# Row-maximum tiles of a causal attention issued in pairs of opposite TensorE row halves

**Profiler page.** One profiled execution on the slowest core, in us unless ns is written; L12 is line 12 of the kernel. 1 busy time (PEld: TensorE's weight loads), 2 busy tenths in 40 slices (PEclk: granted clock), 3 DMA queues, 4 the chain that ended last, 5 costly groups with the idle time before them and its releaser, 6 DMA issues.

```text
span 891.2 us, 13288 instructions
## 1 busy us (share of the span) xinstructions
PE 821.2 (92%) x4876; PEld 582.3 (65%) x4876; DVE 538.9 (60%) x871; ACT 444.6 (50%) x585; POOL 343.6 (39%) x392
## 2 busy tenths in 40 slices
PE   0799998999989999898999999998899999999998
PEld 0578777877868778543443444432688888888886
DVE  5787888787635787965888888882471111112222
ACT  6876778776615332324687787879221111111110
POOL 5787888879931175610344453222110000000000
PEclk9899999999999999966999999999999999999999
DMA  7334334343438121313101110000202222224555
GB/s 193 125 141 140 144 142 165 149 160 119 189 131 301 47 71 54 102 37 96 29 11 37 38 38 23 16 3 1 95 1 95 95 95 98 96 100 151 200 198 195
DMA packets 38538, 91.85 MB, mean 103 GB/s; under 512 B 12478, under 2 KB 21438, under 8 KB 31308
## 3 DMA queue, kind: packets, MB, share of 16 engines
q1 hardware_dynamic: 38460, 91.01, 30.1%
q10 hardware_dynamic: 16, 0.01, 0.0%
HBM read 62.29 MB, written 28.45 MB: 102 GB/s over the span
## 4 chain that ended last, share of the span: by engine, by line
PE 61%; DVE 17%; ACT 8%; issue 7%; POOL 6%; DMA 1%; SPq 0%; DVEq 0%; POOLq 0%; ACTq 0%
PE ps L1417 7%; PE ps L1418 7%; PE ps L1419 7%; PE ps L1649 6%; DVE maxima L1244 6%; PE ps L1572 5%; PE ps L1437 4%; PE ps L1439 4%; PE ps L1438 4%; PE ps L1631 3%; ACT lines L891 3%; DVE ps L1100 2%; DVE ps L1096 2%; POOL w_scaled L715 2%; ACT probs L1022 1%
## 5 line engine op out<-in xcount | busy, mean ns | idle before, releaser
L1244 DVE TENSOR_REDUCE maxima<-ps 128x1 f32<-128x512 f32 (+3 forms) x320 | 183.3, 630 | 33.1 <-PE ps L1578 24.3
L1022 ACT ACTIVATE probs<-ps,qk_unscale 128x1024 f32<-128x1024 f32 (+1 forms) x192 | 164.5, 898 | 67.9 <-PE ps L1631 66.2
L1417 PE MATMUL ps<-xT_hi,wT 128*128 128x512 f32 x448 | 179.2, 400 | 9.7 <-DVE wT L1108 7.4
L1418 PE MATMUL ps<-xT_hi,wT 128*128 128x512 f32 x448 | 177.0, 395 | 0.0
L1419 PE MATMUL ps<-xT_lo,wT 128*128 128x512 f32 x448 | 177.0, 395 | 0.0
L1115 DVE TENSOR_TENSOR hid<-silu_g,ps 128x512 f32<-128x512 f32 (+1 forms) x56 | 38.3, 685 | 132.2 <-PE ps L1419 131.5
L1572 PE MATMUL ps<-stack_k,stack_q 48*128 48x512 f16 (+3 forms) x384 | 106.3, 344 | 6.2 <-DVE maxima L1244 4.7
L845 POOL TENSOR_SCALAR_AFFINE_SELECT probs<-probs 128x256 f32<-128x256 f32 x128 | 52.2, 409 | 153.3 <-ACT probs L1022 153.3
L1417 PEld LDWEIGHTS ps<-xT_hi,wT 128*128 128x128 f32 x448 | 85.7, 191 | 29.6 <-DVE wT L1108 10.1
L1419 PEld LDWEIGHTS ps<-xT_lo,wT 128*128 128x128 f32 x448 | 85.7, 191 | 18.4
L904 ACT ACTIVATE silu_g<-ps 128x512 f32<-128x512 f32 x56 | 33.0, 592 | 129.3 <-PE ps L1419 129.2
(11 more groups left out here) (138 smaller groups left out, 1376.0 us busy)
## 6 DMA issues: line engine op xcount, KB each, us to landing
wT<-weights_split SPq DMA_DIRECT2D x35, 1024.0 KB, 4.8
weights_split<-wT SPq DMA_DIRECT2D x21, 1024.0 KB, 3.9
codes<-in_L_ffn_gate_q SPq DMA_DIRECT2D x14, 256.0 KB, 3.0
codes<-in_L_ffn_up_q SPq DMA_DIRECT2D x14, 256.0 KB, 3.3
codes<-in_L_ffn_down_q SPq DMA_DIRECT2D x14, 256.0 KB, 3.0
raw_w<-in_L_attn_qkv_w SPq DMA_DIRECT2D x4, 768.0 KB, 6.0
stack_q<-qk_rows SPq DMA_DIRECT2D x42, 64.0 KB
stack_k<-qk_rows SPq DMA_DIRECT2D x42, 64.0 KB
```

The lines of the kernel that those rows point to most:

```text
L1022: act.activation(probs[step % 3][pair][:, :, c:HALF], ps[:, 2 * pair:2 * pair + 2, c:HALF], ACT.Exp, scale=qk_unscale[:, 1:2]).then_inc(ex ...
L1244: dve.tensor_reduce(maxima[:, c // BANK, st, heads[0]:heads[-1] + 1:2], ps[:, side_bank(item), 0:len(heads) * width].rearrange("p (j n) -> ...
L1417: pe.matmul(bank, w[0], xT_hi[:, kt, cols], start=kt == 0, stop=False)
L1418: pe.matmul(bank, w[1], xT_hi[:, kt, cols], start=False, stop=False)
```

**Timings so far.**

| | before |
|---|---|
| median of 3 runs | 892.52 us (888.47 to 892.65) |
| profiled execution: its own time / its span | 892.93 us / 891.2 us |
| TensorE (PE) busy | 821.2 us (92%) |
| VectorE (DVE) busy | 538.9 us (60%) |
| ScalarE (ACT) busy | 444.6 us (50%) |
| GpSimd (POOL) busy | 343.6 us (39%) |
| mean granted TensorE clock | 0.975 |

**Reference program.**

```python
x = x + 0.5 * ffn(layernorm(x))
x = x + attn(layernorm(x))      # below
x = x + 0.5 * ffn(layernorm(x))

def attn(h):                    # S = 1024, E = 512, H = 32, D = 16
    qkv = h @ qkv_w + qkv_b
    q, k, v = split(qkv)        # each to (s, H, D)
    q, k = rope(q, cos, sin), rope(k, cos, sin)
    scores = einsum('bqhd,bkhd->bhqk', q, k) / sqrt(D)
    scores = scores + (1.0 - causal) * MASK_VAL
    probs = softmax(scores)
    return einsum('bhqk,bkhd->bqhd', probs, v) @ out_w + out_b
```

**Modification.** The plan now places max tiles two by two, and a new function issues both tiles of a pair together: for each head of the tile, first the score matmuls of both tiles, then both first mask matmuls, then both second ones. The two tiles of a pair have the same rows and columns and heads of opposite row halves. A pair waits for both of its banks before its first matmul. Maxima tiles in the stage of the projections are still issued one by one. In group 0, at step 3, two pairs of group 1 now stand ahead of `max_rows` of the second half (one tile before), and at least six tiles of group 1 are placed in that step. The sum for the scale of q and k goes to PSUM bank 3 in place of bank 2, and the wait for its reduction goes with it.

```diff
--- before.py
+++ after.py
@@ -395,31 +395,38 @@
             for n in range(NPV):
                 side = []
                 if late and n < HT - 1:
-                    side += late[n * len(late) // (HT - 1):(n + 1) * len(late) // (HT - 1)]
+                    pairs = len(late) // 2
+                    a, b = 2 * (-(-n * pairs // (HT - 1))), 2 * (-(-(n + 1) * pairs // (HT - 1)))
+                    side += [late[i:i + 2] for i in range(a, b, 2)]
                 while k < len(work) and (sum(cost[:k]) * sum(columns) < sum(cost) * sum(columns[:n + 1])):
-                    side.append(work[k])
-                    k += 1
+                    side.append(work[k:k + 2])
+                    k += 2
                     if k == NMAX_LOW + 6:
-                        side.append(("max_rows", g + 1, 0))
-                if n == (0 if g > 0 else HT - 1):
-                    side.insert(1, ("max_rows", g, 1))
+                        side.append([("max_rows", g + 1, 0)])
+                if g == 0 and n == HT - 1:
+                    side += [work[i:i + 2] for i in range(k, 6, 2)]
+                    k = max(k, 6)
+                    side.insert(2, [("max_rows", g, 1)])
+                if g > 0 and n == 0:
+                    side.insert(1, [("max_rows", g, 1)])
                 if n == 1 and g > 0:
-                    side.insert(1, ("turn_ctx", g - 1, 1))
+                    side.insert(1, [("turn_ctx", g - 1, 1)])
                 if n == HT + 2:
-                    side.insert(1, ("turn_ctx", g, 0))
+                    side.insert(1, [("turn_ctx", g, 0)])
                 if g == GROUPS - 1 and n in (NPV - 4, NPV - 3):
-                    side.append(("out_turn", g, n - NPV + 4))
+                    side.append([("out_turn", g, n - NPV + 4)])
                 if g == GROUPS - 1 and n == NPV - 1:
-                    side.append(("out_proj", g, 0))
+                    side.append([("out_proj", g, 0)])
                 a, b = -(-len(side) // 3), -(-2 * len(side) // 3)
-                plan += [("score", g, n, 0)] + side[:a] + [("score", g, n, 1)] + side[a:b]
+                parts = [[item for block in part for item in block] for part in (side[:a], side[a:b], side[b:])]
+                plan += [("score", g, n, 0)] + parts[0] + [("score", g, n, 1)] + parts[1]
                 if n > 0:
                     plan.append(("pv", g, n - 1))
                 elif g > 0:
                     plan += [("pv", g - 1, NPV - 1), ("take_ctx", g - 1, 1)]
                 if n == HT:
                     plan.append(("take_ctx", g, 0))
-                plan += side[b:]
+                plan += parts[2]
             return plan
 
         ATTEND = [item for g in range(GROUPS) for item in group_plan(g)]
@@ -1256,7 +1263,7 @@
                 add_tile(1, 1, t)
                 if t == 0:
                     dve.wait_ge(squares_summed, 1)
-                    dve.tensor_reduce(norm_squared[:, 0:1], ps[:, 2, 0:KT + 1], AX.X, ALU.add).then_inc(norm_taken, 1)
+                    dve.tensor_reduce(norm_squared[:, 0:1], ps[:, 3, 0:KT + 1], AX.X, ALU.add).then_inc(norm_taken, 1)
                 dve.wait_ge(x_updated, ST - t)
                 dve.bn_stats(stats[:, st, :], xres[:, st, :]).then_inc(norm_stats, 1)
                 dve.wait_ge(norm_stats, 2 * ST - t)
@@ -1510,7 +1517,7 @@
                 if last:
                     kind, n = last[-1]
                     pe.wait_ge(qk_biased if kind == "qk" else v_taken, n + 1)
-                elif bank == 2:
+                elif bank == 3:
                     pe.wait_ge(norm_taken, 1)
                 elif bank >= 4:
                     pe.wait_ge(x_updated, ST)
@@ -1580,6 +1587,42 @@
                                         tile_position=(jj * SLOT, 0))
                 ins.then_inc(side_ready, 1)
 
+            def score_max_pair(g, n):
+
+                if n == 0:
+                    pe.wait_ge(stack_loaded[g % 3], 16 * (12 * (g // 3 + 1) + 2))
+                tiles = [(*MAX_TILES[n + b], side_bank(("max", g, n + b))) for b in range(2)]
+                for b in range(2):
+                    wait_side_bank(("max", g, n + b))
+                st, c, width = tiles[0][:3]
+                diagonal = c + width == (st + 1) * P
+                for h in range(len(tiles[0][3])):
+                    end = (h + 1) * width
+                    last = h == len(tiles[0][3]) - 1
+                    for _, _, _, heads, bank in tiles:
+                        jj, a = heads[h] % 2, heads[h] // 2
+                        rows = slice(jj * SLOT, jj * SLOT + KA)
+                        ins = pe.matmul(ps[:, bank, end - width:end], stack_q[g % 3][rows, a, st * P:(st + 1) * P],
+                                        stack_k[g % 3][rows, a, c:c + width], start=True, stop=not diagonal,
+                                        tile_position=(jj * SLOT, 0))
+                        if last and not diagonal:
+                            ins.then_inc(side_ready, 1)
+                    if not diagonal:
+                        continue
+                    for _, _, _, heads, bank in tiles:
+                        jj = heads[h] % 2
+                        half_rows = slice(jj * SLOT, jj * SLOT + SLOT)
+                        pe.matmul(ps[:, bank, end - P:end], ident_rows[half_rows, 0, :], mask_rows[half_rows, 0, :],
+                                  start=False, stop=False, tile_position=(jj * SLOT, 0))
+                    for _, _, _, heads, bank in tiles:
+                        jj = heads[h] % 2
+                        half_rows = slice(jj * SLOT, jj * SLOT + SLOT)
+                        ins = pe.matmul(ps[:, bank, end - SLOT:end], ident_rows[half_rows, 1, :],
+                                        mask_rows[half_rows, 1, SLOT:P], start=False, stop=True,
+                                        tile_position=(jj * SLOT, 0))
+                        if last:
+                            ins.then_inc(side_ready, 1)
+
             def turn_max_rows(g, half):
 
                 item = ("max_rows", g, half)
@@ -1594,7 +1637,7 @@
             pe.wait_ge(raw_split, KT)
             pe.wait_ge(squared, KT + 1)
             pe.wait_ge(const_set, 7)
-            pe.matmul(ps[:, 2, 0:KT + 1], all_ones[:, :], squares[:, :], start=True, stop=True).then_inc(squares_summed, 1)
+            pe.matmul(ps[:, 3, 0:KT + 1], all_ones[:, :], squares[:, :], start=True, stop=True).then_inc(squares_summed, 1)
             for kind, *at_item in QKV_PLAN:
                 if kind == "qk":
                     project_qk(at_item[0])
@@ -1608,8 +1651,8 @@
                     turn_max_rows(*at_item)
 
             for kind, g, *rest in ATTEND:
-                if kind == "max":
-                    score_max(g, rest[0])
+                if kind == "max" and rest[0] % 2 == 0:
+                    score_max_pair(g, rest[0])
                 if kind == "max_rows":
                     turn_max_rows(g, rest[0])
                 if kind == "score":
```

**Predicted.** No engine alone was taken to bound the attention, but a chain of waits across engines. From 892.5 us, 8.4 us (1.2 us a group over seven groups) and 1.5 us in group 0 leave 882.6 us; predicted 883 us, 80% range 873 to 892.

**Effect.** The kernel now needs 5.5% more time.

| | before | after |
|---|---|---|
| median | 892.59 us (888.47 to 896.09, 4 runs) | 940.69 us (935.39 to 948.17, 4 runs) |
| ratio to before | | 1.0547 (95% interval 1.0462 to 1.0632) |
| profiled execution: own time / span | 892.93 / 891.2 us | 940.38 / 938.3 us |
| TensorE busy | 821.2 us (92%) | 818.1 us (87%) |
| mean granted TensorE clock | 0.975 | 0.952 |

The kernel is 5.5% slower.

A forecast was written before the change was run, and what follows sets the result against it.

The forecast's parts named there:

- diagonal tiles don't run together unless they are issued in pairs: Max tiles' matmuls in the attention: masks keep diagonal tiles apart; issued in pairs they need about half of TensorE's time.
- 2 us of it would come off the chain of waits: Max tiles in the attention: pairing takes an estimated 2 us a group off the chain's 7.1 us.
- the max tiles' share of the chain: Max tiles' matmuls in the attention's chain of waits: 25.4% or 7.1 us a group, mostly in tiles that pairing helps.
- 43.8 us as TensorE's wait for banks: Attention: VectorE and TensorE wait for each other, and TensorE waits 43.8 us for banks.
- the wait for two banks of three gives back 0.8 us a group: Ahead of each pair in the attention: waiting for two free banks of three loses 0.8 us a group.
- strongest way to the other side: Wait for a second bank costs more than pairing saves: 0.2 us on 20 pairs, less 2 us, gives 906 us; slower 0.10.
- the six tiles around the first group's turn save 1.5 us: Group 0, idle times for max_rows (1.83 us) and the DMA (1.69 us): tiles of group 1 fill part, 1.5 us.
- bank 3 for bank 2 is worth nothing: The change from PSUM bank 2 to bank 3: no gain that the prediction could see.

**Why the prediction was wrong.**

The kernel was forecast 1% faster, at 883 us with a range of 873 to 892 us, and it took 940.7 us, 5.5% more. The main cause: two parts of the change each open idle time on TensorE in the attention, where TensorE, VectorE and ScalarE hand work to each other in a fixed order, and TensorE's clock then falls for stretches of it. A middle group went from 27.85 to 34.18 us, with TensorE idle 8.8 us of it in place of 1.6 us. Either part is enough by itself: the wait of a pair for two banks, alone, made the kernel 5.1% slower, and the new order of the plan, alone, 3.6%.

- **That diagonal tiles don't run together unless they are issued in pairs, and take half of TensorE's time then: wrong in its premise, and the saving is small.** The pair took 0.47 us for two diagonal tiles of 512 columns. Issued one after the other behind a wait for both banks, the same two took 0.48 us, and the kernel before ran two of 384 columns together as well: the masks between them don't keep them apart. Tiles with two heads did gain, 0.45 for 0.59 us a pair of 128 columns and 0.56 for 0.74 us a pair of 256, about 0.6 us a group (an estimate from its four such pairs). TensorE's busy time in a group fell from 26.27 to 25.42 us, but with the new order and the wait alone it was 24.65 us at full clock, so this fall is not the interleaving's. The page "TensorEngine Tiling (Array Packing)" of the Trainium skill, section "PSUM Bottleneck", says: "Tiling speeds up TensorE but not PSUM evacuation". The trace agrees in that the reductions that empty the banks did not shorten, 24.16 us a group before and 24.94 us after; but what made the group longer is idle time, for VectorE too.
- **That 2 us of it would come off the chain of waits: not borne out.** The prediction took the max tiles' share of the chain (25.4%, or 7.1 us a group) as time to be won. It shows only which engine was last, one after the other. With both the order and the wait a group took 32.32 us at full clock, and 27.85 us before. The prediction also read 43.8 us as TensorE's wait for banks; that was the weight loads' wait, and the matmuls of the max tiles stood only 1.7 us for reductions in that stretch of 175 us. After the change they stood 29.4 us in the same stretch.
- **That the wait for two banks of three gives back 0.8 us a group: the step that failed by size.** With nothing changed but this wait, the old order and the old issue kept, the kernel took 936.2 us (ratio 1.0508, interval 1.0460 to 1.0556), and a group at full clock 31.72 us: 3.9 us a group, five times the estimate. Most of the rest of its 43 us went with a lower clock in half of the groups and in the first window. A pair can start only when all but one of the outstanding tiles are reduced; TensorE then stands with the second scores and pv behind it. In the changed kernel ten such idle times in a group come to 5.9 us. The prediction's own strongest way to the other side named this mechanism, and its price, 0.2 us on each of 20 pairs or 4 us a group, fits the 3.9 us. Its 906 us were too few because it took 2 us a group off again for pairing, and had neither the order nor the clock in it.
- **That the order of the plan costs nothing: a term that was missing.** With the new order alone, tiles issued one by one with their own waits, the kernel took 928.8 us (ratio 1.0363, interval 1.0317 to 1.0408), 35.8 us more than before. Whole pairs leave steps of a group without a max tile between scores and pv, where TensorE idles 1.2 to 1.5 us for the masked probs, and put nothing behind pv in others. The group at full clock took 29.82 us. Moving pairs into the empty steps brought 914.8 us, by the clock: the group at full clock was even 30.56 us. What in the order costs those 2 to 3 us a group at full clock was not separated.
- **That the clock stays: a second missing term.** The prediction used durations at full clock, since the groups ran at 1.00. With the new order alone, TensorE idled 1.2 us, and 1.9 us later its clock was 0.50 for 10.2 us. Five useless matmuls in each of the two empty places of a group, with everything else kept, took the time from 928.8 to 916.1 us and all middle groups back to 1.00. That is 12.6 us of the 35.8 us that the order costs, and the useless work has a cost of its own. In the changed kernel the same work gave 932.4 us, against 940.7 us, with overlapping intervals (1.0410 to 1.0505 and 1.0462 to 1.0632), and in three of six middle groups the clock still fell; one that kept it took 32.61 us. So of the 6.3 us that a group became longer, most is waits and the smaller part the clock (an estimate from 34.18, 32.61 and 27.85 us). The page "TensorE: Matmul & The Clock Gate" of the Trainium skill, section "A second HAM failure mode: psum-queue depth-cycling", describes a kernel whose small idle times between groups of matmuls, while PSUM banks cycle, make the clock swing; this trace agrees that the clock swings, with 0.3 to 0.8 us idle ahead of pairs and 1.3 to 1.5 us ahead of pv, and a clock of 0.82 to 0.95. Such waits don't lower it each time: with the old order and the wait for two banks, three of six middle groups kept 1.00. What decides between them stays open.
- **That the six tiles around the first group's turn save 1.5 us: not borne out.** The 1.83 us in which TensorE stood for the negated maxima are gone, but the wait for the DMA behind the turn grew from 1.69 to 2.82 us. The window of this group took 35.13 us after and 32.19 us before; with the order alone, which holds these tiles too, 32.34 us.
- **That bank 3 for bank 2 is worth nothing:** not tried alone. The first maxima were combined at 402.86 us after and at 403.78 us before, so nothing large comes from it.

The costs don't add up: the order costs 35.8 us, the wait on the old order 43.3 us, both together 56.5 us (949.4 us). At full clock, too, the wait costs less on the new order: 3.9 us a group on the old one, 0.7 us on the new one in the one pair of groups that can be compared (29.82 and 30.56 us, the first middle group of each). The sum was not taken apart further.

**What to carry to other kernels.**

Before two pieces of work are interleaved, look in the trace whether they already run together when nothing holds the second one back. Where three engines pass work through three banks, count what a reordering does to the slack between them, not what it saves on one engine: a wait for two banks in place of one leaves the reader one tile fewer to work on while the writer stands. Before work is bundled, list the plan step by step and look for steps that end up empty ahead of a wait. And where the busiest engine is TensorE, treat new gaps in its work as a risk to its clock (here gaps of 1.2 to 1.5 us, whose filling brought the full clock back), and look at the granted clock of the stretch first when the time moves more than the busy times do.

**What was not expected of the hardware.**

- Useless work made a kernel faster: ten matmuls of 512 columns a group, about 2.5 us of TensorE time, took it from 928.8 to 916.1 us by holding the clock at 1.00.
- The fall of the clock outlasts what came before it: in one stretch 10.2 us at 0.50, with TensorE busy for 10.12 us of it, after 1.2 us idle and 1.9 us of work at 1.00.
- With the wait for two banks on the old order, two neighbouring middle groups took 31.72 us at a clock of 1.00 and 36.54 us at 0.81, 4.8 us apart in one execution, and the next one took 31.72 us at 1.00 again.
- Matmuls of opposite row halves ran together though the masks of the first tile stood between them in the order of issue: 0.48 us for two diagonal tiles of 512 columns, issued one after the other.
